# Decay matrices of the delta rule: from matmuls into PSUM to rows spread by DMA and prepared by GpSimd

**Trace summary.** How to read it: one execution, slowest core, us unless ns; L and a number is a source line. 1 busy time by engine, 2 the same in 40 slices (tenths; PEclk the granted TensorE clock), 3 DMA queues, 4 the chain that set the end, 5 groups by cost and what they waited for, 6 DMA issues and landing times.

```text
span 4047.0 us, 87734 instructions
## 1 busy us (share of the span) xinstructions
PE 3365.9 (83%) x35932; PEld 2417.1 (60%) x35932; DVE 2161.1 (53%) x4781; ACT 1461.0 (36%) x3415; POOL 810.4 (20%) x860
## 2 busy tenths in 40 slices
PE   3588888888888888888867769767499999999998
PEld 3366666666666666766756657656355555545554
DVE  5456667555677655668434545434344454455444
ACT  1444443444444434444223332113244333433331
POOL 0000010300001300100337652345311101101110
PEclk7789997788898788888578979888799999999989
DMA  4200000300000200000246633275410110010000
GB/s 143 96 18 18 23 8 15 98 18 23 18 13 18 95 7 28 23 8 18 80 162 218 196 108 110 97 232 194 144 37 17 48 43 32 22 42 27 16 17 16
DMA packets 192699, 257.62 MB, mean 64 GB/s; under 512 B 32304, under 2 KB 144432, under 8 KB 191920
## 3 DMA queue, kind: packets, MB, share of 16 engines
q1 hardware_dynamic: 165296, 193.13, 14.9%
q0 software_dynamic: 18432, 50.49, 3.5%
q10 hardware_dynamic: 8576, 8.39, 0.6%
HBM read 170.95 MB, written 81.00 MB: 62 GB/s over the span
## 4 chain that ended last, share of the span: by engine, by line
PE 62%; DVE 14%; ACT 6%; issue 6%; DMA 6%; POOL 3%; SPq 0%; POOLq 0%; DVEq 0%; ACTq 0%
PE banks L522 5%; PE banks L2788 5%; DVE s_d_kq L615 3%; PE banks L2360 3%; PE banks L2344 2%; PE banks L751 2%; PE banks L1170 2%; PE banks L2602 2%; PE banks L531 2%; PE banks L905 2%; PE banks L2372 2%; PE banks L903 2%; PE banks L740 2%; PE banks L2512 2%; PE banks L919 2%
## 5 line engine op out<-in xcount | busy, mean ns | idle before, releaser
L522 PE MATMUL banks<-s_d_xT,s_w_qkvg 128*128 128x512 f32 x640 | 358.6, 688 | 31.3 <-DMA s_d_xT<-xnT 17.8
L615 DVE SCALAR_TENSOR_TENSOR s_d_kq<-banks,s_conv_w,s_d_kq 128x511 f32<-128x511 f32 (+2 forms) x384 | 285.8, 745 | 43.7 <-ACT s_d_kq L567 33.7
L2474 ACT ACTIVATE s_g_pT<-banks 128x1536 f32<-128x1536 f32 (+1 forms) x96 | 153.0, 1594 | 424.5 <-PE banks L2362 424.4
L2438 DVE TENSOR_REDUCE s_g_nmax<-banks 128x4 f32<-128x512 f32 (+3 forms) x128 | 188.0, 1490 | 175.6 <-PE banks L2346 175.6
L1759 PE MATMUL banks<-s_q_xsT,s_q_w 128*128 x1008 | 174.7, 300 | 92.7 <-POOL s_q_w L1712 53.9
L1759 PEld LDWEIGHTS banks<-s_q_xsT,s_q_w 128*128 128x128 f32 x1008 | 161.3, 208 | 132.5 <-issue 119.8
L2788 PE MATMUL banks<-s_m_we,s_m_tT 128*128 128x512 f32 x512 | 236.8, 608 | 3.6 <-DVE s_m_x L2851 3.2
L522 PEld LDWEIGHTS banks<-s_d_xT,s_w_qkvg 128*128 128x128 f32 x640 | 125.8, 216 | 137.5 <-issue 112.0
L593 ACT ACTIVATE s_d_square<-banks 128x128 f32<-128x128 f32 x512 | 134.7, 277 | 195.1 <-PE banks L551 195.1
L567 ACT ACTIVATE s_d_kq<-banks,s_conv_w 128x512 f32<-128x512 f32 x128 | 87.9, 687 | 313.6 <-PE banks L522 313.4
L1812 DVE SCALAR_TENSOR_TENSOR s_q_hm<-s_q_lrow,s_q_w,s_q_hT 128x128 f32<-128x128 f32 x252 | 94.3, 375 | 186.3 <-ACT s_q_hT L1791 168.2
(11 more groups left out here) (385 smaller groups left out, 7830.8 us busy)
## 6 DMA issues: line engine op xcount, KB each, us to landing
s_q_w<-w12p SPq DMA_DIRECT2D x128, 257.0 KB, 5.4
s_q_xs<-xs SPq DMA_DIRECT2D x32, 516.0 KB, 4.3
s_r_xT<-xfT SPq DMA_DIRECT2D x12, 1024.0 KB, 6.0
s_r_work<-xf SPq DMA_DIRECT2D x24, 512.0 KB, 4.5
og<-s_d_o SPq DMA_DIRECT2D x16, 512.0 KB, 2.9
s_o_og<-og SPq DMA_DIRECT2D x16, 512.0 KB, 4.5
s_x_in<-x SPq DMA_DIRECT2D x8, 512.0 KB, 4.7
xf<-s_xf_rows SPq DMA_DIRECT2D x8, 512.0 KB, 3.9
```

The lines of the kernel that those rows point to most:

```text
L522: ins = e.matmul(bk[6 + j % 2][:], w[:, par, c, self.COL[what] + h * P:self.COL[what] + (h + 1) * P], xT[:, c, :], start=(c == 0), stop=(c ...
L615: e.scalar_tensor_tensor(d[:, a:], bk[6 + j % 2][:, 0:SEQ - a], cw[:, par, k0 + 3 - a:k0 + 4 - a], d[:, a:], ALU.mult, ALU.add).then_inc(s ...
L2438: e.tensor_reduce(self.nmax[:, t, :].rearrange("p (k d) -> p k d", k=4)[:, :, 16], psum[:, 0:4, a:a + (t + 1) * P], AX.X, ALU.max, negate= ...
L2474: e.activation(self.pT[c][:], psum[:, 0:4, 0:self.COLUMNS[c]], ACT.Exp).then_inc(self.exped, 1)
```

**Timings so far.**

| what | value |
|---|---|
| time, median of 3 runs | 4060.62 us (4051.17 to 4064.44) |
| time of the profiled execution | 4048.71 us |
| its span | 4047.0 us |
| TensorE matmul busy | 3365.9 us (83%) |
| VectorE busy | 2161.1 us (53%) |
| ScalarE busy | 1461.0 us (36%) |
| GpSimd busy | 810.4 us (20%) |
| from 185 to 2010 us (the delta rule): TensorE, VectorE, ScalarE, GpSimd busy | 1552.70, 1146.14, 789.91, 246.91 us |
| granted TensorE clock there, share of full speed | 0.84 |

**Reference program.**

```python
x = L0_attn_x
xn = _layernorm(x, axis=-1)
x = x + _L0_attn_ref(xn, ...) + _L0_ffn_ref(xn, ...)
xn = _layernorm(x, axis=-1)
x = x + _L1_attn_ref(xn, ...) + _L1_ffn_ref(xn, ...)

# in _L0_attn_ref
beta = jax.nn.sigmoid(x @ Wb) * 2.0
g = -jnp.exp(A_log)[None, None, :] * jax.nn.softplus(x @ Wa + dt_bias[None, None, :])
alpha = jnp.exp(g)
def step(state, inp):
    q_t, k_t, v_t, a_t, b_t = inp
    retained = jnp.einsum('bhvk,bhk->bhv', state, k_t)
    a4 = a_t[..., None, None]
    b4 = b_t[..., None, None]
    rk = retained[..., None] * k_t[:, :, None, :]
    vk = v_t[..., None] * k_t[:, :, None, :]
    state = a4 * (state - b4 * rk) + b4 * vk
    o_t = jnp.einsum('bhvk,bhk->bhv', state, q_t)
    return (state, o_t)
```

**Modification.** A setup stage before the delta rule now also transposes the running sums on TensorE and stores them in DRAM as rows of 128 (`sums`). For each pair two DMAs spread the four rows of a tile over all 128 partitions of E. GpSimd adds -G[s] and sets the part under the diagonal to -1e30 by a select, and ScalarE takes one exponential over 128x512. This is done one pair ahead: the load at step 10, GpSimd's part at step 16 and the exponential after level 4 of the pair before. The mask matmuls and those of the sums leave TensorE, and the second half of the key products no longer waits for the exponential. The buffer T6, which lay in E[1], moves to the lower half of M's first tile.

```diff
@@ -340,9 +341,10 @@
         e.dma_start(self.ab[:].rearrange("p b t k h -> p b (t k h)"), D["ab"].rearrange("b p n -> p b n")).then_inc(self.ab_in, 16)
         for q in range(2):
             e.wait_ge(self.made, 4 * (q + 1))
-            e.wait_ge(self.on_scalar, 4 + 3 * (q + 1))
+            e.wait_ge(self.on_scalar, 5 + 3 * (q + 1))
             e.dma_start(D["kinds"][q].rearrange("p k t h -> p (k t h)"), out[:, q].rearrange("p k t h -> p (k t h)")).then_inc(self.kinds_out, 16)
-        e.wait_ge(self.kinds_out, 32)
+        e.dma_start(D["sums"].rearrange("(c p) n -> p c n", p=P), self.rows[:]).then_inc(self.kinds_out, 16)
+        e.wait_ge(self.kinds_out, 48)
         e.sem_inc(g.over, 1)
 
     def vector(self, e):
...
@@ -393,11 +395,13 @@
         e.activation(g.ea[:], g.alog[:], ACT.Exp).then_inc(me, 1)
         e.activation(m[:].rearrange("p (n h) -> p n h", h=HEADS), b_in, ACT.Sigmoid).then_inc(me, 1)
         e.wait_ge(self.logits, 9)
+        e.wait_ge(self.sums, 2)
+        e.activation(self.rows[:], g.bank[2][:, 0:2 * P].rearrange("p (c n) -> p c n", c=2), ACT.Copy).then_inc(me, 1)
         for q in range(2):
             e.activation(out[:, q, 4], src(az, q), ACT.Exp).then_inc(me, 1)
             e.activation(out[:, q, 5], src(sp, q), ACT.Exp).then_inc(me, 1)
             e.activation(out[:, q, 6], src(self.z, q), ACT.Exp).then_inc(me, 1)
-        e.wait_ge(me, 10)
+        e.wait_ge(me, 11)
         e.sem_inc(g.over, 1)
 
     def tensor(self, e):
...
@@ -406,7 +410,11 @@
         e.wait_ge(self.logits, 6)
         e.matmul(bk[0][:, 0:N], g.upper[:], self.gg[:], start=True, stop=True)
         e.matmul(bk[1][:, 0:N], g.ones[:], self.gg[:], start=True, stop=True).then_inc(self.sums, 1)
-        e.wait_ge(self.sums, 1)
+        e.wait_ge(self.logits, 7)
+        for c in range(2):
+            ins = e.transpose(bk[2][:, c * P:(c + 1) * P], self.az[:, c * P:(c + 1) * P], g.ident[:])
+        ins.then_inc(self.sums, 1)
+        e.wait_ge(self.sums, 2)
         e.sem_inc(g.over, 1)
 
     def gpsimd(self, e):
...
@@ -460,7 +468,7 @@
         self.XT, self.TB = (sb(n, [P, 2 * H, 32]) for n in ("d_XT", "d_TB"))
         self.E = two("E", [P, H, P])
 
-        self.T6 = self.E[1][64:P].rearrange("p h n -> p (h n)").rearrange("p (a n) -> p a n", n=64)
+        self.T6 = self.M[64:P, 0].rearrange("p h n -> p (h n)").rearrange("p (a n) -> p a n", n=64)
         self.Dm = [sb(f"d_DD{j}", [P, H, P]) for j in range(4)]
         self.Pf = two("Pf", [P, 2, H, P])
         self.S, self.R, self.U, self.T1 = (sb(n, [P, H, 64]) for n in ("d_S", "d_R", "d_U", "d_T1"))
...
@@ -650,16 +659,6 @@
         g, par, m, p = self.g, n % 2, 2 * n + t // 2, t % 2
         kd, kq = self.kd[par], self.kq[n % 3]
         low, high = self.setup_banks(p)
-        if m:
-            if p == 0:
-                e.wait_ge(self.D_made, 2 * (m - 1) + 1)
-            else:
-                e.wait_ge(self.P_half, m)
-        e.matmul(low[:].rearrange("p (h n) -> p h n", h=H), g.identb[:], g.negm[:, None, :].broadcast_to((P, H, P)), start=True, stop=False, skip_group_check=True)
-        e.wait_ge(self.kd_in[par], 16 * (n // 2 + 1))
-        for h in range(H):
-            ins = e.matmul(low[:, h * P:(h + 1) * P], kd[:, 0, t, h:h + 1].broadcast_to((P, P)), g.upper[:], start=False, stop=True, skip_group_check=True)
-        ins.then_inc(self.G, 1)
         e.wait_ge(self.silu, 10 * n + 10)
         if m:
             if p == 0:
...
@@ -670,24 +669,40 @@
             ins = e.matmul(high[:, h * 256:h * 256 + 256].rearrange("p (a n) -> p a n", a=2), kq[:, h, 0, t * P:(t + 1) * P], kq[:, h, :, t * P:(t + 1) * P], start=True, stop=True)
         ins.then_inc(self.KQ, 1)
         yield
-        e.wait_ge(self.E_made, 4 * (2 * m + p) + 4)
+        if m:
+            if p == 0:
+                e.wait_ge(self.D_made, 2 * (m - 1) + 1)
+            else:
+                e.wait_ge(self.P_half, m)
         for h in (2, 3):
             ins = e.matmul(low[:, (h - 2) * 256:(h - 2) * 256 + 256].rearrange("p (a n) -> p a n", a=2), kq[:, h, 0, t * P:(t + 1) * P], kq[:, h, :, t * P:(t + 1) * P], start=True, stop=True)
         ins.then_inc(self.KQ, 1)
         yield
 
-    def setup_scalar(self, e, n, t):
-        par, m, p = n % 2, 2 * n + t // 2, t % 2
-        low, _ = self.setup_banks(p)
-        if m and p == 0:
-            e.wait_ge(self.D_made, 2 * (m - 1) + 1)
-        elif m:
-            e.wait_ge(self.Z_made, 6 * m)
-        e.wait_ge(self.G, 2 * m + p + 1)
-        for h in range(H):
-            e.activation(self.E[p][:, h, :], low[:, h * P:(h + 1) * P], ACT.Exp, bias=self.kd[par][:, 1, t, h:h + 1]).then_inc(self.E_made, 1)
-        yield
-        yield
+    def decays_sync(self, e, m):
+
+        n = m // 2
+        if m:
+            e.wait_ge(self.D_made, 2 * m)
+        for p in range(2):
+            first = (n // 2 * TPB + 2 * (m % 2) + p) * HEADS + 4 * (n % 2)
+            source = self.g.dram["sums"][ds(first, H), :].rearrange("h n -> (h n)")[None, :].broadcast_to((P, H * P))
+            e.dma_start(self.E[p][:].rearrange("p h n -> p (h n)"), source).then_inc(self.rows_in, 16)
+
+    def decays_gpsimd(self, e, m):
+        n, kd = m // 2, self.kd[m // 2 % 2]
+        e.wait_ge(self.rows_in, 32 * (m + 1))
+        e.wait_ge(self.kd_in[n % 2], 16 * (n // 2 + 1))
+        for p in range(2):
+            t, E = 2 * (m % 2) + p, self.E[p]
+            e.tensor_tensor(E[:], E[:], kd[:, 1, t, :, None].broadcast_to((P, H, P)), ALU.add).then_inc(self.apart, 1)
+            e.wait_ge(self.apart, 4 * m + 2 * p + 1)
+            e.affine_select(E[:], E[:], [[0, H], [1, P]], ALU.is_ge, -1e30, base=0, channel_multiplier=-1).then_inc(self.apart, 1)
+
+    def decays_scalar(self, e, m):
+        for p in range(2):
+            e.wait_ge(self.apart, 4 * m + 2 * p + 2)
+            e.activation(self.E[p][:], self.E[p][:], ACT.Exp).then_inc(self.E_made, 1)
 
     def setup_vector(self, e, n, t):
         g, par, m, p = self.g, n % 2, 2 * n + t // 2, t % 2
...
@@ -695,13 +710,13 @@
         low, high = self.setup_banks(p)
         e.wait_ge(self.scaled, 4 * n + 4)
         if m and p == 0:
-            e.wait_ge(self.T_made, 6 * m)
+            e.wait_ge(self.Z_made, 6 * m)
+        e.wait_ge(self.E_made, 2 * m + p + 1)
         for half in range(2):
             b = low if half else high
             e.wait_ge(self.KQ, 4 * m + 2 * half + p + 1)
             for h in (2 * half, 2 * half + 1):
                 c0 = (h % 2) * 256
-                e.wait_ge(self.E_made, 4 * (2 * m + p) + h + 1)
                 ins = e.scalar_tensor_tensor(M[:, h, :], b[:, c0:c0 + P], kd[:, 2, t, h:h + 1], E[:, h, :], ALU.mult, ALU.mult)
             if half:
                 ins.then_inc(self.M_made, 1)
...
@@ -779,11 +794,8 @@
     def invert_scalar(self, e, n, pair):
         bk, m = self.g.bank, 2 * n + pair
         M, X, Mc, TB = self.M, self.X, self.Mc, self.TB
-        both = [self.setup_scalar(e, n, 2 * pair + p) for p in range(2)]
-        for _ in range(2):
-            for p in range(2):
-                next(both[p])
-                yield
+        for _ in range(4):
+            yield
         e.wait_ge(self.M_made, 2 * m + 2)
         for b in (2, 3):
             ins = e.activation(Mc[32 * b:32 * b + 32], self.block(M, b, b), ACT.Copy)
...
@@ -797,6 +809,8 @@
             if l == 5:
                 self.split_scalar(e, m)
             yield
+            if l == 4 and m + 1 < 2 * self.CALLS:
+                self.decays_scalar(e, m + 1)
             yield
             if l == 5:
                 e.wait_ge(self.Z_made, 6 * m + 5)
...
@@ -885,7 +899,9 @@
             e.wait_ge(self.X_split, m)
             e.wait_ge(self.X_lower, m)
         e.tensor_copy(self.Xc[:], self.g.eye[:, None, :].broadcast_to((P, 2 * H, 32))).then_inc(self.eye_set, 1)
-        for _ in range(6 + 24):
+        for step in range(6 + 24):
+            if step == 16 and m + 1 < 2 * self.CALLS:
+                self.decays_gpsimd(e, m + 1)
             yield
...
@@ -1016,15 +1032,20 @@
             yield
 
     def invert_sync(self, e, n, pair):
-        for _ in range(6 + 24):
-            yield
-
-    def walk(self, e, project, invert, state, beside):
+        m = 2 * n + pair
+        for step in range(6 + 24):
+            if step == 10 and m + 1 < 2 * self.CALLS:
+                self.decays_sync(e, m + 1)
+            yield
+
+    def walk(self, e, project, invert, state, beside, first=None):
 
 
 
 
         finish(project(e, 0))
+        if first is not None:
+            first(e, 0)
         last = iter(())
         for n in range(self.CALLS):
             ahead = project(e, n + 1) if n + 1 < self.CALLS else iter(())
```

More of the change, by code:

```diff
@@ L333, in __init__ @@
         self.out = sb("kinds", [P, 2, KINDS, TILES, 4])
+        self.rows = sb("decay_rows", [P, 2, P])
         self.ab_in, self.kinds_out = g.sem("decays_ab_loaded"), g.sem("decays_kinds_stored")
@@ L475, in __init__ @@
```

(10 more changed lines are left out.)

**Predicted.** The prediction took TensorE as the engine nearest to full in the delta rule, VectorE and ScalarE waited for only at hand-overs. Terms -100 - 32 + 32 + 3 gave close to -97 us, likeliest 3970 us, range 3900 to 4035 us.

**Effect.** The kernel now needs 2.8% less time.

The changed kernel takes 3947.86 us (median of 9 runs, 3920.05 to 3976.11), the kernel before 4060.04 us (median of 10). The ratio is 0.9719, 95% interval 0.9688 to 0.9750: 112 us, or 2.8%, less.

A forecast was written before the change was run, and what follows sets the result against it.

The forecast's parts named there:

- The path: Delta-rule pairs: mask and sum matmuls, with a table load in one pair, stand in the chain, about 3 us a pair.
- The term of TensorE's matmuls: Delta rule: removing mask and running-sum matmuls from the chain saves 3.1 us a pair, 32 x 3.1 = 100 us.
- The term of the waits: VectorE's idle time before the decay-matrix products, much of it overlapping the matmuls: another 1 us a pair saved, 32 us.
- The charge for the exponentials inside the inverse: Table load and reload between two levels of the inverse, where ScalarE's copy is waited for: 1 us a pair, 32 us added.
- The rows and GpSimd: Two row loads a pair, four GpSimd passes of some 4 to 6 us, with about four steps (7 us) of lead.
- The slower outcome of about 4090 us: Rows or GpSimd late, ScalarE stands before the exponential mid-inverse, 4 to 5 us a pair lost; chance of slower 0.09.
- The start: The setup stage's transposes and store, paid once: a few us, entered as 3 us added.
- The sum: Whole kernel: -100 - 32 + 32 + 3, close to -97 us; chance of faster 0.84.

**Why the prediction was right, and where its sum was off.**

Two words for the parts of the delta rule: for each of the 32 pairs of tiles a "setup" makes the products with the decay matrices, from the last matmul of one inverse to the first of the next, and an "inverse" follows. A call handles two pairs, a first and a second.

**The main cause.** The change takes 112 us (2.8%) off the kernel because the way to a pair's decay matrices no longer leads over TensorE inside the setup. That has two parts of like size, and each was shown by putting it back. (1) TensorE's own work: with only the mask matmuls and those of the running sums put back, read by nobody, the kernel took 4020.2 us, 72 us more than the changed one. (2) The dependency: with the matmuls back and the exponentials at the start of their own setup the kernel took 4007.3 us, and when the exponentials then also had to wait for the matmuls, nothing else changed, 4065.3 us, 58 us more and about the time before the change (4058.0 us in that comparison). About half of what was gained was a wait, and no work. The parts don't simply add up: in the order exponentials moved back, matmuls back, wait back, the steps are 13 us (within the noise), 46 and 58 us, so the matmuls are worth 46 to 72 us, depending on where the exponentials stand.

**The path.** The prediction put the gain in the setup, where the first matmuls, the table load and the exponentials stood before VectorE's products. This was right: the setups fell from 482 to 361 us in sum in the profiled executions, and everything outside them grew by 33 us.

**The term of TensorE's matmuls** was taken as 3.1 us a pair, 100 us, read from the chain of a setup in which nothing but TensorE stood until VectorE began. It measured 46 to 72 us in the medians, and 48 us in the setups of the profiled execution with the matmuls alone put back, 1.5 us a setup. One chain of 3.14 us was made the price of all 32. It was that of a call's first pair, and even those setups fell by only 1.9 us each with the whole change, those of a second pair by 5.8 us. In the second pair of the same stretch a batch of sums and then a table load of 1.28 us stood in the chain, which was already the sign that one price doesn't fit both.

**The term of the waits** was taken as 1 us a pair, 32 us, since VectorE's idle time before these products overlapped the same matmuls. It measured 58 us. The step that failed is the reading of the overlap: VectorE's wait was not only the length of the matmuls but what came in a row after them, a table load of 1.28 us that ScalarE could begin only after the wait, then the exponential. The trace before had it (engine, line, what was waited for: us in total, times, longest us), ScalarE's table loads waiting for the sums and VectorE waiting for the exponentials:

```profile
ACT L688 <- PE banks L661: 149.5, 31, 9.2
DVE s_d_M L705 <- ACT s_d_E L688: 139.0, 48, 4.5
```

After the change VectorE waited for an exponential once:

```profile
DVE s_d_M L720 <- ACT s_d_E L705: 5.4, 1, 5.4
```

Idle time is not yet a price: when the wait alone was put back, ScalarE stood idle 64.6 us before its table loads in the setups of the first pairs and 77.0 us in those of the second pairs, and yet 56 of the 58 us were lost in the second pairs, where nearly every tile needs its own table load after the wait.

The Trainium skill, page "ScalarE: Activation LUTs", section "What ACT_TABLE_LOAD costs", puts the table load at about 1283 ns and a full switch with its drain at about 2.66 us. The first number is the trace's in every load. The second isn't seen here: in the changed kernel a load began at 1006.34 us, 0.02 us after the copy before it, and the exponential at 1007.63 us, so the switch took 1.3 us. The same holds for 146 of its loads that came within 0.1 us of the operation before: 1.31 us in the median from the end of that one to the start of the next.

**The charge for the exponentials inside the inverse**, 32 us, can't be confirmed. Moved back to the start of their own setup, they gave 3961.3 us in place of 3947.9 us, with overlapping intervals, where the charge would have had it faster. The inverses are 19 us longer after the change in the profiled execution, and with the exponentials moved they were 1341 us again, as before; but with the matmuls back as well they were 1364 us, with the exponentials at the same place. So the 19 us aren't pinned on anything.

**The rows and GpSimd** came in time, as forecast: the add took 1.04 us, the select 0.63 us, and ScalarE waited for GpSimd 3.7 us in all. The slower outcome of about 4090 us had as its condition that rows or GpSimd come late, and that didn't occur. (Its 4 to 5 us a pair in place of 1 give 4059 to 4091 us; the forecast named the upper end.) But "an engine that is nearly idle" was too kind: with the row loads and the adds doubled, the kernel took 4014.0 us, 66 us more, though ScalarE waited for GpSimd only 5.3 us. Some of that is the contention told in the last section; the rest stays open.

**The start** cost 11 us where 3 us were put down. About 8 of them came before the first pair: the first matmul of the projections began at 158.6 us after and at 150.7 us before, for the load of its input was issued at 146.1 and not 139.6 us. Some 3 us of this lateness were there when the stage that makes the sums began, from no part of the change that the trace shows. The rest came in that stage and with the first two row loads, which stand before the load of the input in the queue. What is left of the 11 us goes with the first pair, which has no pair before it to hide behind: GpSimd's add came at 208.2 us, the exponential at 210.1 us, and VectorE waited its 5.4 us there.

**The sum** came out near, 97 us forecast for 112 us measured in the medians and 88 us between the two profiled executions, and part of that is luck. The matmuls were taken too high by 28 to 54 us and the waits too low by about 26 us, which partly cancels: 132 us forecast for both, 121 us measured in the setups. The 35 us charged on the other side stand beside 33 us by which all else grew, but not in the places that the forecast gave for them.

**What to carry to other kernels.**

When an engine waits for a second one that waits for a third, read both waits before pricing the work: here a removed dependency was worth as much (58 us) as the removed matmuls (46 to 72 us), and moving the exponentials still earlier was worth nothing that could be measured. The table load, an instruction that needs no data, started only when the wait in front of it was over, after 149.5 us of idle time in sum; if the operands can be ready without the busy engine, it goes into idle time. And one setup's chain is not every setup's: the two kinds of setup here gained 1.9 and 5.8 us. Work moved to an idle GpSimd isn't free for that alone: the change gave it 109 us, and what was outside the setups grew by 33 us, from causes that were not taken apart; 73 us more of it, with the row loads doubled, cost 66 us.

**What the runs showed of the hardware.**

A GpSimd pass over SBUF stretches VectorE operations that read both inputs from SBUF: an add of 128x256 rose from 425 ns (longest 0.43 us) to 484 ns (longest 1.08 us) with the change and 564 ns (longest 3.18 us) with the row loads and GpSimd's adds doubled; the one beside it with an input in PSUM stayed at 410 ns. That GpSimd does it, and not the loads, is seen from the single records. After the change 46 of the 64 adds met no instruction of GpSimd, and they took 424 to 427 ns; of the 18 that overlapped with one, nine took over 500 ns. Doubled, the six over 500 ns all overlapped with one, and the 54 that met none again took at most 427 ns. Of the operation with an input in PSUM 18 overlapped with GpSimd after the change too, and none took over 426 ns. Here is the longest, from the timeline of the kernel with the doubled part (start us, us, engine, line, what):

```profile
1928.63 1.04 POOL L700 TENSOR_TENSOR s_d_Ex<-s_d_Ex,s_d_kinds 128x512 f32<-128x512 f32 x1
...
1929.37 3.17 DVE L960 TENSOR_TENSOR s_d_R<-s_d_v,s_d_R 128x256 f32<-128x256 f32 x1
1929.63 0.63 POOL L702 TENSOR_SCALAR_AFFINE_SELECT s_d_E<-s_d_E 128x512 f32<-128x512 f32 x1
...
1930.23 1.03 POOL L699 TENSOR_TENSOR s_d_E<-s_d_E,s_d_kinds 128x512 f32<-128x512 f32 x1
...
1931.22 1.03 POOL L700 TENSOR_TENSOR s_d_Ex<-s_d_Ex,s_d_kinds 128x512 f32<-128x512 f32 x1
1932.22 0.81 POOL L702 TENSOR_SCALAR_AFFINE_SELECT s_d_E<-s_d_E 128x512 f32<-128x512 f32 x1
```

One operation of VectorE lasted through several of GpSimd's in a row. Here is how long the operations on GpSimd took in the two kernels, with minimum, median and maximum in ns, first after and then doubled:

```profile
L698 POOL TENSOR_TENSOR s_d_E<-s_d_E,s_d_kinds x64: 1033/1038/1569, 208.2 to 1866.7; 128x512 f32<-128x512 f32 x64
```

```profile
L699 POOL TENSOR_TENSOR s_d_E<-s_d_E,s_d_kinds x64: 1028/1038/3033, 213.5 to 1930.2; 128x512 f32<-128x512 f32 x64
```

GpSimd was held up in its turn: most adds took 1.04 us, the longest 1.57 and 3.03 us, and the last of these ran beside a VectorE operation of 2.62 us with two inputs in SBUF. The Trainium skill, page "SBUF — State Buffer", section "Who interferes with whom", says that a `tensor_tensor` of VectorE with both inputs in SBUF contends with GpSimd's reads, and that one with at most one input in SBUF doesn't, outside certain faster modes. The trace agrees on both counts, and it shows that either engine can be the one that waits.
